# Window attention on eight cores: the transposes of the last tile's probabilities ahead of this tile's subtraction of maxima

## The chip, the cores and the metric

The kernel runs on the 8 cores of one Trainium2 chip. Each core works alone on one half of one of the four images; no core waits for another. The metric is the device time in microseconds (us) of the slowest core, as the median of several runs.

## The reference, cut to what matters

The input is normalised by groups of channels over the whole image, rolled by four pixels and cut into windows of 8 x 8 pixels. In each window 64 queries attend to 16 keys, which are the maxima of 2 x 2 pixels. There are 6 heads of 32 channels, a relative bias, and a mask for the windows that the roll has wrapped around. The input is added to the result.

```python
q = (xq @ Wq + bq)          # 64 queries of a window
k = (xd @ Wk + bk)          # 16 keys: maxima of 2 x 2 pixels
v = (xd @ Wv + bv)
attn = einsum(q * scale, k) + bias
attn = where(mask, -inf, attn)
probs = softmax(attn, axis=-1)
out = einsum(probs, v) @ Wo + bo
x = x + out                 # the attention's input is groupnorm(x)
```

## The kernel before, in words

**Two phases.** For the first 170 us or so a core streams the image through VectorE for the statistics of the group norm. Then it computes 64 tiles; a tile is 8 windows, 512 queries and 128 keys. All that follows concerns these tiles.

**Folding.** The kernel never forms q. It folds Wq into the keys (`folded_key`) and Wo into the values (`folded_value`), so that the scores are the tokens times the folded keys, and the output is the probabilities times the folded values. Values and probabilities are kept as an f16 high part and an f16 low part.

**The order is written out by hand.** Each engine has a program of its own in which one loop over `j` takes a step of several tiles at a time, and semaphores connect the programs. There is no scheduler. In step `j` TensorE (the loop at L897) does, in this order: the second half of the attention of tile j-3; the scores of tile j (`score`); the folded keys of j+1 (`fold_keys`, which waits until VectorE has finished the low folded values of tile j, semaphore `v_fv`, and then frees ScalarE to copy them); keys and values of j+2 (`keys_values`); the subtraction of this tile's maxima (`subtract_maxima`, L834); the transposes of the last tile's probabilities (`transpose_probs`, L839); the folded values of j+1 (`fold_values`, which waits for ScalarE's copy of the folded keys, `a_fk`); the first half of the attention of j-2; and the bias of the next scores (`score_bias`, which waits for the exponentials `a_exp` and for ScalarE's copy `a_kv`).

**The two steps at issue.** `subtract_maxima(j)` is one matmul of 384 columns that takes VectorE's row maxima `top` off the scores in PSUM; it waits for `v_max`, and its semaphore `p_sub` releases ScalarE's exponentials (`exps`, L690). A matmul in `keys_values` of the same step already waits for the same maxima. `transpose_probs(j - 1)` is four transposes of 128 x 96 that put the scaled probabilities into PSUM. It waits for two things: `g_probs`, GpSimd's scaling of the probabilities of tile j-1 (L364), and `v_p`, VectorE's low part of the probabilities of tile j-2 (`pl`, L577), which reads the PSUM that the transposes overwrite. Its semaphore `p_t` releases ScalarE's high part (`ph`, L697), a later entry of ScalarE's program.

**What follows the exponentials.** On ScalarE, in program order: the folded keys (L676), the exponentials (L690), the copy of keys and values (L669), the high folded values (L684), `ph` (L697), and the high keys. On VectorE: the sums of the exponentials (L566), their reciprocal (L573), the low folded values (L554, released by ScalarE's high ones), the output (L583), the next maxima (L560), `pl` (L577) and the pooling of a later tile (L472, L481), which releases GpSimd. At the end, in the step of the last tile (j = 63), there are neither folded keys nor keys and values to compute, so `subtract_maxima` stands right behind the scores.

In a row of the profile, L721 and L730 are the helpers through which TensorE's matmuls are recorded, so the operands tell them apart: `ps<-top,minus_ident` is the subtraction, `ps<-ident,scores` (L844) the transposes, `ps<-kv,wq` the folded keys, `ps<-out_bias,ones_pairs` the first matmul of the folded values, and `ps<-bias,two_ident` that of the next scores.

Of the kernel before, what the change touches and what calls it, by code (L numbers as in the profile page):

```python
# [108 lines left out]
def inside(n):  # L109
    return 0 <= n < STEPS  # L110


def attention_kernel(nc, x, stat_source, wkv, wqt, wo, bv, bo, key_bias, rel_bias, masks, out):

    with ExitStack() as ctx:
# [63 lines left out]
        def acc(at, n, rows=slice(0, 128)):  # L179
            return ps[rows, at:at + n]  # L180
# [89 lines left out]
        def _(pool):  # L270
# [76 lines left out]
            def tokens_b(n, half):  # L347
                own, _, cols = halves[half]
                affine(z_b[n % ZS][0:CB, cols], x_buf[n % SLOTS][own, 0:TB], own, 1).then_inc(g_z, 1)
# [367 lines left out]
        def _(pe):  # L717
            def mm(o, left, right, start=False, stop=False):


                return nc.tensor.matmul(o, left, right, start=start, stop=stop, skip_group_check=True)  # L721
# [23 lines left out]
            def keys_values(n):  # L745
                k = n % 2
                if n < EARLY:
                    pe.wait_ge(v_low, 2 * n + 2)
                else:
                    pe.wait_ge(g_low, 2 * (n - EARLY) + 2)  # L750
                if n:
                    pe.wait_ge(a_kv, n)
                if n >= 5:
                    pe.wait_ge(v_y, n - 4)
                operand = [(0, kh_a[k]), (0, kl_a[k]), (1, kh_a[k]), (2, k_b[k]), (3, k_b[k])]
                for part in (1, 2, 0):
                    if part == 0 and n >= 2:
                        pe.wait_ge(v_max, n - 1)
                    cols = slice(128 * part, 128 * part + 128)
                    o = acc(P_K + 128 * part, KEYS)  # L760

                    first = part == 1 or part == 0 and n < 2
                    for step, (s, t) in enumerate(operand):
                        times = mm_loaded if step == 1 else mm
                        last = times(o, wkv16[:, s, cols], t[:], start=first and step == 0,
                                     stop=part == 1 and step == 4)
                    if part != 1:
                        last = mm(o, key_bias16[:, cols], ones_rows[:], stop=True)
                last.then_inc(p_kv, 1)
# [13 lines left out]
            def fold_keys(n):  # L783

                pe.wait_ge(a_kv, n + 1)
                if n:
                    pe.wait_ge(v_fv, 2 * n)
                for part in range(2):
                    for h in TURNS[0]:
                        folded_key(n, h, part)  # L790

                for h in TURNS[1]:
                    folded_value(n, h)
                for part in range(2):
                    for h in TURNS[1]:
                        last = folded_key(n, h, part)
                last.then_inc(p_fk, 1)

            def fold_values(n):

                pe.wait_ge(a_fk, n + 1)
                if n == 0:
                    pe.wait_ge(s_bias, 16 * 8)
                rows = head_rows(BIASED, CB)
                mm(acc(value_columns(BIASED), C), ones_pairs[rows], out_bias[rows], start=True)
                for h in TURNS[0]:
                    last = folded_value(n, h)
                last.then_inc(p_fv, 1)

            def score_bias(n):  # L810
                if n:
                    pe.wait_ge(a_exp, n)

                pe.wait_ge(a_kv, min(n + 2, STEPS))
                o = of_scores()
                mm(o, two_ident[:], bias16[:, None, :].to_broadcast([128, WH, HK]), start=True)
                if n >= STEPS - BLOCKS:
                    mm(o, mask_left[:], masks16[:, 0:1].to_broadcast([128, WH, HK]))
                if n % BLOCKS == BLOCKS - 1:
                    mm(o[:, WH - 1, :], mask_left_last[:], masks16[:, 1])  # L820

            def score(n):
                k = n % ZS
                pe.wait_ge(g_z, 3 * n + 3)
                pe.wait_ge(a_fk, n + 1)
                o = of_scores()
                for part, (z, rows) in enumerate(((z_a[k], 128), (z_b[k], ZB))):
                    for w in (0, 4, 1, 5, 2, 6, 3, 7):
                        p = slice(NQ * (w // WH), NQ * (w // WH) + NQ)
                        last = mm(o[p, w % WH, :], z[0:rows, NQ * w:NQ * w + NQ],  # L830
                                  folded_k[n % 2][0:rows, :, part, NK * w:NK * w + NK])
                last.then_inc(p_s, 1)

            def subtract_maxima(n):  # L834
                pe.wait_ge(v_max, n + 1)
                mm(acc(P_S, WH * HK).rearrange("p (a n) -> p a n", n=NK), minus_ident[:],
                   top[:, :, None].to_broadcast([128, WH * HEADS, NK]), stop=True).then_inc(p_sub, 1)

            def transpose_probs(n):  # L839
                pe.wait_ge(g_probs, n + 1)  # L840
                if n:
                    pe.wait_ge(v_p, n)
                for g in range(WH):
                    last = nc.tensor.transpose(acc(P_T + 128 * g, 128, slice(0, HK)),  # L844
                                               scores[n % 2][:, g].rearrange("p h n -> p (h n)"), ident[:])
                last.then_inc(p_t, 1)
# [36 lines left out]
            def keep_warm(count, at=P_X):  # L883
                for _ in range(count):
                    mm(acc(at, KV), wkv16[:, 0, 0:CA], wkv16[:, 0], True, True)
# [11 lines left out]
            for j in range(-2, STEPS + 3):  # L897
                if inside(j - 3):
                    attend(j - 3, 1)
                if inside(j):  # L900
                    score(j)
                if inside(j + 1):
                    fold_keys(j + 1)
                if inside(j + 2):
                    keys_values(j + 2)
                if j == -2:
                    keep_warm(WARM_FOLDS, P_T)
                if inside(j):
                    subtract_maxima(j)
                if inside(j - 1):  # L910
                    transpose_probs(j - 1)
                if inside(j + 1):
                    fold_values(j + 1)
                if inside(j - 2):
                    attend(j - 2, 0)
                if inside(j + 1):
                    score_bias(j + 1)
# [77 lines left out]
```

## Time and profile before

| | us |
|---|---|
| Time, median of 3 runs | 584.19 (582.93 to 585.88) |
| The profiled execution's own time | 584.38 |
| Its span on the slowest core (core 5) | 582.7 |
| Spans of the eight cores | 577.5 to 582.7 |
| TensorE's matmuls busy | 412.8 (71%) |
| VectorE busy | 471.4 (81%) |
| ScalarE busy | 287.6 (49%) |
| GpSimd busy | 337.7 (58%) |

The shares mix the two phases. In the first, VectorE and the DMAs work and TensorE idles; in the second TensorE is busy in nearly every slice. All rows are of core 5. The granted TensorE clock is 0.990 to 0.995 of full speed on all eight cores.

### The profile page before, as it was taken

To read this page: it belongs to the slowest core of one execution; us is meant where nothing else is said; L and a number is where in the kernel's file an instruction comes from. 1 tells how busy PE (TensorE), PEld (TensorE's weight loads), DVE (VectorE), ACT (ScalarE), POOL (GpSimd) and SP (SyncE) were. 2 spreads that over 40 slices of the span, in tenths; PEclk is the share of its full clock that TensorE was granted. 3 is DMA by queue.
4 is the path that set the end of the run, shared out by engine and by line. 5 is a ranking of instruction groups with operands and counts; after the bars stand their busy time and mean duration, and the time that the engine had idled before them with its cause. 6 is when DMAs were issued, how large, how long until landed. Compare 5 with 4: busy or idle time off the path is not lost.

```text
span 582.7 us, 21014 instructions; the slowest of 8 cores (577.5 to 582.7 us)
## 1 busy us (share of the span) xinstructions
PE 412.8 (71%) x9046; PEld 343.3 (59%) x7830; DVE 471.4 (81%) x810; ACT 287.6 (49%) x580; POOL 337.7 (58%) x608
## 2 busy tenths in 40 slices
PE   0000000000377999999999999999999999999995
PEld 0000000000146788888888888888888887888874
DVE  2689987888884788888888888888888888888856
ACT  1000000000025776776767767767777677677662
POOL 7000000000026788878888888888888887888841
PEclk9999999999997999999999999999999999999999
DMA  8999999999913687999989988989999989888656
GB/s 231 335 344 339 343 336 335 340 340 337 344 66 70 161 225 206 229 246 225 227 208 247 211 230 228 224 222 233 219 233 235 243 221 208 241 226 227 183 160 190
DMA packets 82005, 140.80 MB, mean 242 GB/s; under 512 B 9586, under 2 KB 59124, under 8 KB 75764
## 3 DMA queue, kind: packets, MB, share of 16 engines
q1 hardware_dynamic: 80784, 138.45, 85.4%
q8 instruction: 67, 1.10, 1.0%
q10 hardware_dynamic: 1124, 1.01, 0.7%
q14 instruction: 30, 0.25, 0.2%
HBM read 76.50 MB, written 25.17 MB: 174 GB/s over the span
## 4 chain that ended last, share of the span: by engine, by line
PE 61%; SPq 3%; ACT 2%; DVE 1%; issue 1%; DMA 1%; POOL 0%; DVEq 0%; ACTq 0%; POOLq 0%
PE ps L721 52%; PE ps L730 5%; PE ps L844 4%; SPq L236 2%; DMA vw<-folded_v 1%; DVE folded_v L554 1%; ACT folded_v L684 1%; ACT folded_k L676 1%; SPq L227 1%; ACT scores L690 0%; SPq L247 0%; POOL scores L364 0%; ACT kv L669 0%; DVE pl L577 0%; DVE x_buf L583 0%
## 5 line engine op out<-in xcount | busy, mean ns | idle before, releaser
L522 DVE BATCH_NORM_STATS2 stats<-stat_x 128x6 f32<-128x512 f32 x192 | 117.2, 678 | 32.2 <-DMA stat_x<-stat_source 32.0
L676 ACT ACTIVATE folded_k<-ps 128x1024 f32<-128x1024 f32 (+1 forms) x128 | 96.9, 809 | 93.5 <-PE ps L721 93.5
L554 DVE TENSOR_TENSOR folded_v<-ps,folded_v 128x768 f16<-128x768 f32 (+1 forms) x128 | 91.0, 753 | 23.1 <-ACT folded_v L684 23.1
L721 PEld LDWEIGHTS ps<-ph,vw 96*128 96x128 f16 (+1 forms) x2048 | 77.4, 104 | 27.4 <-issue 26.1
L721 PE MATMUL ps<-ph,vw 96*128 96x64 f16 (+1 forms) x2048 | 91.7, 196 | 1.2 <-DVE pl L577 1.0
L721 PE MATMUL ps<-wkv 128*128 128x384 f16 x56 | 11.6, 363 | 111.3 <-DVE stats L522 111.3
L368 POOL TENSOR_TENSOR rstd<-spread,power 128x2 f32<-128x2 f32 x1 | 0.8, 843 | 152.9 <-DVE spread L537 152.9
L730 PE MATMUL ps<-pl,vw 96*128 96x64 f16 (+1 forms) x1024 | 82.2, 193 | 0.0
L644 ACT ACTIVATE kh_a<-pooled,shift,rstd 128x128 f16<-128x128 f32 x2 | 1.0, 498 | 161.6 <-DVE shift L542 161.6
L684 ACT ACTIVATE folded_v<-ps 128x768 f16<-128x768 f32 (+1 forms) x128 | 76.4, 650 | 1.7 <-DMA vw<-folded_v 0.8
L721 PE MATMUL ps<-kv,wq 32*128 32x128 f32 x1536 | 75.3, 290 | 1.8 <-DVE folded_v L554 1.7
L721 PEld LDWEIGHTS ps<-wkv 128*128 128x128 f16 x56 | 5.9, 111 | 116.5 <-DVE stats L522 112.4
L323 POOL TENSOR_SCALAR z_b<-x_buf,rstd,shift 64x256 f32<-64x256 f32 x128 | 71.6, 559 | 0.4 <-POOL z_b L323 0.2
L721 PE MATMUL ps<-wo,kv 32*128 32x192 f32 x768 | 70.9, 353 | 0.0
L721 PEld LDWEIGHTS ps<-kv,wq 32*128 32x128 f32 x1536 | 63.1, 188 | 10.1 <-issue 2.8
L566 DVE TENSOR_REDUCE total<-scores 128x24 f32<-128x384 f32 x64 | 35.4, 553 | 41.1 <-ACT scores L690 41.1
L364 POOL TENSOR_TENSOR scores<-scores,inverse 128x384 f32<-128x384 f32 x64 | 53.7, 839 | 18.3 <-DVE inverse L573 13.6
L721 PE MATMUL ps<-kh_a,wkv 128*128 128x128 f16 x384 | 61.6, 222 | 0.9 <-DVE k_b L506 0.9
L583 DVE SCALAR_TENSOR_TENSOR x_buf<-ps,x_buf 128x768 f32<-128x768 f32 (+1 forms) x65 | 60.7, 936 | 0.9 <-PE ps L721 0.9
L355 POOL TENSOR_TENSOR kl_a<-pooled_a,kh_a 128x128 f16<-128x128 f32 x62 | 53.3, 859 | 5.7 <-ACT k_b L663 1.0
L323 POOL TENSOR_SCALAR pooled_b<-pooled,rstd,shift 64x64 f32<-64x64 f32 x124 | 48.7, 393 | 12.2 <-POOL z_b L323 12.1
L721 PE MATMUL ps<-folded_k,z_a 128*64 128x96 f32 x1024 | 55.3, 250 | 0.0
(105 smaller groups left out, 990.2 us busy)
## 6 DMA issues: line engine op xcount, KB each, us to landing
stat_x<-stat_source SPq DMA_DIRECT2D x48, 1024.0 KB, 22.3
vw<-folded_v SPq DMA_DIRECT2D x384, 96.0 KB, 3.7
x_buf<-x SPq DMA_DIRECT2D x64, 384.0 KB, 5.8
y<-x_buf SPq DMA_DIRECT2D x63, 384.0 KB, 4.4
wkv<-Wkv ACTq DMA_DIRECT2D x1, 384.0 KB, 12.8
wq<-Wqt ACTq DMA_DIRECT2D x1, 256.0 KB, 16.8
y<-x_buf SPq DMA_DIRECT2D x1, 256.0 KB, 2.2
wo<-Wo ACTq DMA_DIRECT2D x1, 192.0 KB, 8.0
```

The source lines that it names most:

```text
L323: return nc.gpsimd.tensor_scalar(to, given, rstd[rows, column:column + 1], shift[rows, column:column + 1], ALU.mult, ALU.add)
L355: nc.gpsimd.tensor_tensor(kl_a[k][:], pooled_a[k][:], kh_a[k][:], ALU.subtract).then_inc(g_low, 1)
L364: nc.gpsimd.tensor_tensor(flat, flat, inverse[:, :, None].to_broadcast([128, WH * HEADS, NK]), ALU.mult).then_inc(g_probs, 1)
L522: last = nc.vector.bn_stats(stats[span][:, at:at + 6], stat_x[k][:, BN * b:BN * b + BN])
L554: nc.vector.tensor_tensor(t[:, heads, 1], view, t[:, heads, 0], ALU.subtract).then_inc(v_fv, 1)
L566: nc.vector.tensor_reduce(total[:], scores[n % 2][:].rearrange("p g h n -> p (g h) n"), AX.X, ALU.add).then_inc(v_sum, 1)
L583: return nc.vector.scalar_tensor_tensor(x_buf[k][:, cols], acc(at, TX)[:, cols], 1.0 / UP, x_buf[k][:, cols], ALU.mult, ALU.add)
L676: last = nc.scalar.activation(to, given, ACT.Copy)
L684: nc.scalar.activation(folded_v[n % 2][:, heads, 0], view, ACT.Copy).then_inc(a_fv, 1)
L721: return nc.tensor.matmul(o, left, right, start=start, stop=stop, skip_group_check=True)
L730: return nc.tensor.add_instruction(mybir.InstMatmult(name=nc.get_next_instruction_name(), engine=mybir.EngineType.PE, ins=[nc.tensor.lower ...
L844: last = nc.tensor.transpose(acc(P_T + 128 * g, 128, slice(0, HK)), scores[n % 2][:, g].rearrange("p h n -> p (h n)"), ident[:])
```

## The change

In TensorE's loop two calls trade places. Each keeps its own waits and its own semaphore.

```diff
@@ -905,10 +905,10 @@
                     keys_values(j + 2)
                 if j == -2:
                     keep_warm(WARM_FOLDS, P_T)
+                if inside(j - 1):
+                    transpose_probs(j - 1)
                 if inside(j):
                     subtract_maxima(j)
-                if inside(j - 1):
-                    transpose_probs(j - 1)
                 if inside(j + 1):
                     fold_values(j + 1)
                 if inside(j - 2):
```

Only TensorE's program differs. This is the piece of its difference in the middle of the run, between the end of the keys and values (`ones_rows,key_bias`) and the folded values; what a row waits for stands in brackets:

```order
 L721 MATMUL ps<-ones_rows,key_bias 128x128
-L721 MATMUL ps<-top,minus_ident 128x384 [waits v_max]
-L844 MATMUL ps<-ident,scores 96x128 [waits v_p,g_probs]
-L844 MATMUL ps<-ident,scores 96x128 x3
+L844 MATMUL ps<-ident,scores 96x128 [waits v_p,g_probs]
+L844 MATMUL ps<-ident,scores 96x128 x3
+L721 MATMUL ps<-top,minus_ident 128x384 [waits v_max]
 L721 MATMUL ps<-out_bias,ones_pairs 128x192 [waits a_fk]
```

The four transposes, with their waits for VectorE and GpSimd, now stand ahead of the one matmul that ScalarE's exponentials wait for; what stands behind the pair is as before.

The last piece of the difference is the step of the last tile, where the pair follows the scores (`folded_k,z_b`) and the attention (`ph,vw`) comes behind it:

```order
 L721 MATMUL ps<-folded_k,z_b 64x96 x8
-L721 MATMUL ps<-top,minus_ident 128x384 [waits v_max]
-L844 MATMUL ps<-ident,scores 96x128 [waits v_p,g_probs]
-L844 MATMUL ps<-ident,scores 96x128 x3
+L844 MATMUL ps<-ident,scores 96x128 [waits v_p,g_probs]
+L844 MATMUL ps<-ident,scores 96x128 x3
+L721 MATMUL ps<-top,minus_ident 128x384 [waits v_max]
 L721 MATMUL ps<-ph,vw 128x64 [waits v_y,s_vw1,v_p]
```

Here the transposes now stand between the scores and the wait for this tile's maxima, where nothing stood before.

## Rows read from the trace of the kernel before

**Rows 1.** the page's chain that ended last, share of the span by engine

```profile
PE 61%; SPq 3%; ACT 2%; DVE 1%; issue 1%; DMA 1%; POOL 0%; DVEq 0%; ACTq 0%; POOLq 0%
```

**Rows 2.** busy us by stretch (instructions), PE clock, DMA share, GB/s

```profile
206.00:560.00 354.00, 352.99 (x8041) 298.90 (x6952) 302.13 (x514) 253.20 (x513) 297.62 (x516) 1.00 0.90 224
```

**Rows 3.** waits: who for whom: us, times, longest us

```profile
PEld ps L721 <- ACT folded_k L676: 16.8, 63, 2.9
...
PE ps L721 <- DVE folded_v L554: 1.7, 4, 0.6
```

**Rows 4.** timeline, one tile, TensorE: start us, us, engine line op [idle <-releaser]

```profile
385.37 0.63 PEld L721 LDWEIGHTS ps<-kv,wq 32*128 32x128 f32 x18
...
387.37 0.10 PEld L721 LDWEIGHTS ps<-top,minus_ident 128*128 128x128 bf16 x1
...
387.42 0.33 PE L721 MATMUL ps<-top,minus_ident 128*128 128x384 bf16 x1
387.42 0.51 PEld L844 LDWEIGHTS ps<-ident,scores 128*96 128x96 f32 x4
387.58 0.60 PE L844 MATMUL ps<-ident,scores 128*96 128x128 f32 x4
...
388.14 0.09 PEld L721 LDWEIGHTS ps<-out_bias,ones_pairs 32*128 32x128 f16 x1 [0.21 <-ACT folded_k L676]
...
389.37 0.10 PEld L721 LDWEIGHTS ps<-bias,two_ident 128*128 128x128 f16 x1
```

**Rows 5.** same timeline, the other engines

```profile
383.56 1.42 DVE L554 TENSOR_TENSOR folded_v<-ps,folded_v 128x768 f16<-128x768 f32 x2 [0.28 <-ACT folded_v L684]
...
385.81 0.84 POOL L364 TENSOR_TENSOR scores<-scores,inverse 128x384 f32<-128x384 f32 x1
...
386.22 0.68 DVE L577 TENSOR_TENSOR pl<-ps,ph 96x512 f16<-96x512 f32 x1
...
386.58 1.51 ACT L676 ACTIVATE folded_k<-ps 128x1024 f32<-128x1024 f32 x2 [1.34 <-PE ps L721]
...
387.98 0.50 ACT L690 ACTIVATE scores<-ps 128x384 f32<-128x384 f32 x1
...
388.35 0.51 ACT L669 ACTIVATE kv<-ps 128x384 f32<-128x384 f32 x1
...
389.68 1.42 DVE L554 TENSOR_TENSOR folded_v<-ps,folded_v 128x768 f16<-128x768 f32 x2 [0.28 <-ACT folded_v L684]
```

**Rows 6.** instructions of TensorE by line: busy us, mean ns, idle before

```profile
L844 PE MATMUL ps<-ident,scores 128*96 128x128 f32 x256 | 38.5, 273 | 0.6 <-POOL scores L364 0.5
```

**Rows 7.** chain that ended last, same tile: start us, us on the chain, what

```profile
387.75 0.44 PE ps L844 x4
```

**Rows 8.** timeline of the second tile, where TensorE still waits, TensorE's matmuls

```profile
190.24 0.33 PE L721 MATMUL ps<-top,minus_ident 128*128 128x384 bf16 x1
...
194.06 0.82 PE L721 MATMUL ps<-kv,wq 32*128 32x128 f32 x18 [0.46 <-DVE folded_v L554]
```

**Rows 9.** same stretch, TensorE's weight loads

```profile
194.03 0.66 PEld L721 LDWEIGHTS ps<-kv,wq 32*128 32x128 f32 x18 [0.61 <-issue]
```

**Rows 10.** same stretch, ScalarE

```profile
190.78 0.50 ACT L690 ACTIVATE scores<-ps 128x384 f32<-128x384 f32 x1
```

**Rows 11.** same stretch, VectorE

```profile
192.49 1.42 DVE L554 TENSOR_TENSOR folded_v<-ps,folded_v 128x768 f16<-128x768 f32 x2 [0.28 <-ACT folded_v L684]
```

**Rows 12.** timeline of the last two tiles, TensorE

```profile
565.95 0.34 PE L721 MATMUL ps<-top,minus_ident 128*128 128x384 bf16 x1
...
571.92 0.34 PE L721 MATMUL ps<-top,minus_ident 128*128 128x384 bf16 x1 [0.66 <-DVE top L560]
```

**Rows 13.** timeline of the last two tiles, ScalarE

```profile
567.46 0.50 ACT L690 ACTIVATE scores<-ps 128x384 f32<-128x384 f32 x1
...
572.30 0.49 ACT L690 ACTIVATE scores<-ps 128x384 f32<-128x384 f32 x1 [2.29 <-PE ps L721]
```

**Rows 14.** timeline of the end, all engines

```profile
572.88 0.19 PE L721 MATMUL ps<-ph,vw 96*128 96x64 f16 x1 [0.18 <-DVE x_buf L583]
```

## Prediction, made before the changed kernel ran

> **What bounds the kernel now.** I read the views in this order: the page's chain, the busy time by stretch, the waits, then one tile of the timeline engine by engine, with the first and the last tiles beside it. The chain runs over TensorE for 61% of the span, and the other engines have 2% or less each [rows 1]; what is missing is the start, where the statistics stream. In the stretch of the tiles TensorE has a matmul running for 352.99 of 354.00 us, at a granted clock of 1.00, its 2.4 GHz level, while VectorE is busy for 302.13 and ScalarE for 253.20 [rows 2]. TensorE waits seldom: its weight loads wait for ScalarE's folded keys once in each tile, 16.8 us over 63 times, mostly under cover of running matmuls, and its matmuls wait for VectorE's low folded values only 4 times in the run, 1.7 us together [rows 3]. So moving two pieces of TensorE's work past each other saves nothing by itself: their sum stays. What can change is who receives a result later, and whether that reaches back to TensorE.
>
> **Where the two pieces lie.** In an ordinary tile the subtraction's matmul starts at 387.42, its weights having been loaded at 387.37, and the first transpose starts at 387.58 [rows 4]. So the subtraction holds the array for 0.16 us. The four transposes show a mean of 273 ns each [rows 6], but the four together last 0.60 from the first start to the last end [rows 4], so they start (0.60 - 0.27) / 3 = 0.11 apart, and the chain gives them 0.44 in all [rows 7]. Next come the folded values, whose weights are loaded at 388.14, released by ScalarE's folded keys, which end at 386.58 + 1.51 = 388.09 [rows 4, 5].
>
> **Part 1: the transposes come earlier, by the subtraction's 0.16.** Who gains? ScalarE's `ph` comes after the exponentials, the copy of keys and values and the high folded values in its program, and waits for nothing of TensorE in an ordinary tile. The gain is 0. The transposes need the scaled probabilities, ready at 385.81 + 0.84 = 386.65, and `pl`, ready at 386.22 + 0.68 = 386.90 [rows 5]; their weight load would now stand at 387.37 [rows 4], so neither is late today. The cost is 0 as well.
>
> **Part 2: the subtraction comes later, by the transposes' 0.44.** It starts at 387.42 + 0.44 = 387.86. From the start of this matmul to ScalarE's exponentials takes 0.38 where nothing else holds ScalarE, at the last tile (571.92 to 572.30) [rows 12, 13]. That gives exponentials at 388.24 in place of 387.98 [rows 5]: they were held by ScalarE's own folded keys, which hid part of the distance. The delay is d = **0.26**. It is not more than 0.33 if the subtraction must also wait for all four weight loads of the transposes, which last 0.51 in a row [rows 4] (0.51 + 0.38 - 0.56), and not less than 0.26 - 0.05 = 0.21 if 0.05 of the 0.44 is an effect of the neighbours. Below nothing it can't go, since the order of the matmuls is fixed. I take 0.26, since the row of the chain is for these four transposes in this very place. On TensorE itself the pair still ends by 387.58 + 0.44 = 388.02, ahead of the load at 388.14, so the folded values are not late.
>
> **Where the delay goes.** ScalarE passes it on to the copy of keys and values (388.35, ends 388.86) [rows 5], which the bias of the next scores needs at 389.37 [rows 4]: 0.51 of distance today, 0.25 left, and no cost. Behind it stand the high folded values, and behind those VectorE's low folded values, which wait for ScalarE for 0.28 before each tile and end at 389.68 + 1.42 = 391.10 [rows 5]. They pass it on whole, to 391.36. ScalarE idles 1.34 before its next folded keys [rows 5], so it carries no delay into the next tile by itself. VectorE's and GpSimd's later work shifts by the same d. The one consumer that is close is TensorE's folded keys of the next tile.
>
> **The margin.** Today their weight load stands 385.37 - (383.56 + 1.42) = 0.39 behind the end of the low folded values [rows 4, 5]. Where TensorE does wait for them, in the second tile, the same distance is 194.03 - (192.49 + 1.42) = 0.12 [rows 9, 11]; that is what the signal needs. The margin is 0.39 - 0.12 = **0.27**, against d = 0.26. By these rows the change just fits, with 0.01 to spare, and an ordinary tile keeps its 6.12 us (383.56 to 389.68) [rows 5].
>
> **The terms.** (a) Second tile (step 1), where TensorE already waits 0.46 for the low folded values [rows 8]: the subtraction moves from 190.24 to 190.68, the exponentials from 190.78 to 191.06 [rows 8, 10], and TensorE's next folded keys by the same 0.28. Cost +0.3, since all later work starts from there. (b) Some 60 ordinary tiles: 0.01 of margin each, cost 0. (c) Of the 4 waits for low folded values [rows 3] two come ahead of the first swapped pair and one is (a); the fourth is a hitch in mid-run that so far used up the margin before it cost anything. It would cost up to 0.26 more: +0.3. (d) Last tile (step 63): the transposes fall into the 0.66 that TensorE waits for the maxima [rows 12]. They take 0.44, so the subtraction still starts at 571.92. The attention behind them waits for VectorE's output anyway (0.18 at 572.88) [rows 14], so nothing is gained: 0. (e) Step 62: the subtraction at 565.95 has 1.51 until the exponentials at 567.46 [rows 12, 13], so 0.44 is hidden. The sum is +0.3 + 0.3 = +0.6 on the profiled execution's 584.38 (span 582.7, 1.7 around it), or 585.0. That execution lies 0.2 above the median of the runs, so the forecast is 584.19 + 0.6 = **584.8**.
>
> **The page that speaks against the change.** The rows say that a transpose lasts 273 ns while the next starts after 0.11. The Trainium skill, "TensorE: Matmul & The Clock Gate", Part 4, gives a transpose some 275 ns in a kernel. By this rule the trace agrees on the duration; read as time for which each holds the array, it would make the case below.
>
> **The rivals.**
> 1. *The folded keys become the new wait (slower).* Place: the load at 385.37 in each ordinary tile. It decides from d = 0.27 on, and each 0.01 above that costs 60 x 0.01 = 0.6 us, since the loop from folded keys over subtraction, exponentials and low folded values then sets the tile. With d = 0.33 from the four weight loads it is 60 x 0.06 = 3.6, and with (a) and (c) +4.2: 588.4. For it: the margin is 0.01 by rows of two decimals. Against it: weight loads lie under running matmuls here. Chance 0.13.
> 2. *The wait for `pl` ahead of the subtraction (slower).* The subtraction is now queued behind the transposes' wait for VectorE. With the shift `pl` ends at 387.16, 0.21 ahead of the load at 387.37 [rows 4, 5]; less the 0.12 of a signal 0.09 is left. If the signal takes 0.05 beyond that, the tile grows by it: 60 x 0.05 = 3.0, or 587.8. Chance 0.03.
> 3. *Each transpose holds the array for its 273 ns.* Then the pair takes 4 x 0.27 = 1.09 ahead of the subtraction, d is 1.09 + 0.38 - 0.56 = 0.91, and (0.91 - 0.27) x 60 = 38 us come on top: 623. The 0.44 of the chain speaks against it. Chance 0.01.
> 4. *The end gains.* If the attention of step 63 weren't held by VectorE's output, the 0.44 of the transposes would come off: 584.8 - 0.4 = 584.4. Chance 0.06.
> 5. *Something is gained in each tile*, for example by less contention between VectorE and GpSimd, whose work shifts against TensorE's. TensorE has 1 us of idle time in 354 [rows 2], so I see no room for it. Chance 0.02, at 581 or below.
>
> **How the numbers follow.** The forecast itself has 0.75. The range goes from 583.0, as far below 584.8 as the runs of before lay around their median and a little more, up to 588.4, the first rival's time with its bound; what lies outside are a larger d, rivals 3 and 5, and an unlucky set of runs. A difference of 0.5%, about 2.9 us, is what a measurement of this kernel can tell from no change. Rivals 1 and 3 and the larger part of 2 are slower by more than that, rival 4 and the forecast are within it: slower 0.16, same 0.81, faster 0.03.
>
> **What would show it.** In the changed profile, in an ordinary tile: transposes first, the subtraction's matmul 0.44 behind the first of them; exponentials starting 0.38 after the subtraction, no longer joined to ScalarE's folded keys; the load of the folded keys about 0.13 behind the end of the low folded values in place of 0.39; the tile still 6.12 to 6.13 us. Waits of TensorE for `folded_v` in dozens of tiles, with 6.16 to 6.20 us for a tile, would prove rival 1; idle time ahead of the transposes put down to `pl` rival 2. The forecast is wrong in its size if the subtraction starts more than 0.45 later than now, or if the 0.12 of the signal isn't the same in an ordinary tile.

## The result and the profile after

| | before | after |
|---|---|---|
| Median of 20 runs each, us | 584.38 | 585.91 |
| Lowest run | 581.76 | 583.75 |
| Ratio, with its 95% interval | | 1.0034 (1.0019 to 1.0048) |
| Profiled execution's own time | 584.38 | 586.99 |
| Its span on the slowest core | 582.7 (core 5) | 585.2 (core 1) |

The ratio is 2.0 us (1.1 to 2.8) slower, and the forecast was 0.6 slower. The time lies in the range and the change is within 0.5%; but the difference is real, and three times the size predicted. A second run of the same comparison (`after_again`, below) gave 1.0036. In some executions one half of the chip is disturbed and the time is some per cent longer; the ratios leave these out, and so do the medians given for the four runs with traded waits.

The page's chain and the waits, which answer to [rows 1] and [rows 3]:

```profile
PE 61%; issue 2%; SPq 2%; ACT 2%; DVE 2%; DMA 1%; POOL 0%; DVEq 0%; ACTq 0%; POOLq 0%
```

```profile
PEld ps L721 <- ACT folded_k L676: 21.2, 63, 2.3
...
PE ps L721 <- issue: 4.6, 6, 2.0
...
PE ps L721 <- DVE folded_v L554: 1.5, 5, 0.5
```

TensorE waits for VectorE's low folded values 5 times, where it was 4; rival 1 would have made it dozens. What is new is the middle row: 6 waits, 4.6 us, for nothing that the profile shows ("issue"). On core 5 of before that row has one wait of 0.5.

The middle stretch (busy us by engine with instructions, granted clock, DMA share, GB/s), against [rows 2]:

```profile
206.00:560.00 354.00, 348.49 (x7886) 291.76 (x6813) 294.80 (x503) 249.77 (x506) 288.14 (x507) 1.00 0.89 219
```

The clock is the same, but TensorE has 5.5 us without a matmul, where it had 1.0. Is it every tile, or a few? An ordinary tile first: TensorE, against [rows 4].

```profile
384.93 0.64 PEld L721 LDWEIGHTS ps<-kv,wq 32*128 32x128 f32 x18
...
386.93 0.40 PEld L844 LDWEIGHTS ps<-ident,scores 128*96 128x96 f32 x4
386.98 0.60 PE L844 MATMUL ps<-ident,scores 128*96 128x128 f32 x4
...
387.42 0.33 PE L721 MATMUL ps<-top,minus_ident 128*128 128x384 bf16 x1
387.70 0.09 PEld L721 LDWEIGHTS ps<-out_bias,ones_pairs 32*128 32x128 f16 x1 [0.29 <-ACT folded_k L676]
```

The same tile on VectorE and ScalarE, against [rows 5]:

```profile
383.26 1.42 DVE L554 TENSOR_TENSOR folded_v<-ps,folded_v 128x768 f16<-128x768 f32 x2 [0.20 <-ACT folded_v L684]
...
386.14 1.51 ACT L676 ACTIVATE folded_k<-ps 128x1024 f32<-128x1024 f32 x2 [1.21 <-PE ps L721]
...
387.78 0.49 ACT L690 ACTIVATE scores<-ps 128x384 f32<-128x384 f32 x1
...
388.17 0.49 ACT L669 ACTIVATE kv<-ps 128x384 f32<-128x384 f32 x1
...
388.54 1.20 ACT L684 ACTIVATE folded_v<-ps 128x768 f16<-128x768 f32 x2
...
389.39 1.42 DVE L554 TENSOR_TENSOR folded_v<-ps,folded_v 128x768 f16<-128x768 f32 x2 [0.20 <-ACT folded_v L684]
```

The subtraction starts 387.42 - 386.98 = 0.44 behind the first transpose, as forecast. Counted from the folded keys' load, the exponentials move from 387.98 - 385.37 = 2.61 [rows 4, 5] to 387.78 - 384.93 = 2.85: 0.24 later, where 0.26 was forecast. The tile keeps its 389.39 - 383.26 = 6.13 us. But the load stands 384.93 - (383.26 + 1.42) = 0.25 behind the low folded values, where 0.13 was forecast: only 0.14 of the delay has arrived there.

So an ordinary tile costs nothing. The cost is in a few others. One of them, TensorE's rows and ScalarE's:

```profile
293.64 0.63 PEld L721 LDWEIGHTS ps<-kv,wq 32*128 32x128 f32 x18
...
296.82 0.37 PE L721 MATMUL ps<-kv,wq 32*128 32x128 f32 x1 [2.02 <-issue]
...
297.11 0.23 PEld L721 LDWEIGHTS ps<-kh_a,wkv 128*128 128x128 f16 x2 [2.50 <-issue]
...
297.22 1.02 ACT L676 ACTIVATE folded_k<-ps 128x1024 f32<-128x1024 f32 x1 [3.62 <-PE ps L721]
```

In the midst of the folded keys TensorE stops for 2.02 us. Its matmuls there wait for no semaphore, and ScalarE waits for TensorE, not the other way. What arrives ahead of the restart is a packet of TensorE's own instructions. The page's part on DMA queues (packets, MB, share of 16 engines):

```profile
q8 instruction: 67, 1.10, 1.0%
```

67 packets of 16 KB for TensorE's some 17,260 recorded instructions are some 258 instructions each, about one packet in a tile. The Trainium skill, "Advanced Engine Details and Errata", section "ISA Cache", gives 16 KB and 256 instructions as the unit; by that the trace agrees. In the stop above the packet started at 293.56 and landed at 295.05, and TensorE went on at 296.82.

What a tile takes above its ordinary length I call a **hitch**. Not every hitch is a late packet, but the place at which TensorE goes on tells which are. Number its recorded instructions from 0 in the order of their starts, and take as a gap two matmuls whose starts lie over 0.45 us apart, from 206 to 560. The twelve traces in the upper part of the table below have 197 gaps that end 1.25 to 1.9 us behind a packet's landing. Every one of them ends at place 187 or 188 of a block of 256 instructions; of the 46 other gaps none does. So those 197 are the border between two packets, and I call their cause the **instruction supply**.

Three things are worked out from all eight cores' records of each kernel. **Lead**: the time from the landing of packet k (counted from 0) to the execution of instruction 256 x k + 512, the median of the packets 8 to 59. It is a relative measure, since the border itself lies 68 places sooner. **Late packets**: how many of these packets, 416 over eight cores, landed less than 2.0 us ahead of instruction 256 x k + 444, at the border (the 2.0 was chosen with the traces at hand). **Hitches**: in steps 5 to 60, what tiles take above 6.13 us (6.17 in each fourth), us per core; and how many gaps end 1.25 to 1.9 us behind a packet's landing, over eight cores, out of all gaps.

| kernel | ratio to before (95%) | lead, us | late packets | hitches, us per core | gaps behind a packet |
|---|---|---|---|---|---|
| before |  | 4.58 | 80 | 2.2 | 11 of 15 |
| before_again | 0.9993 (0.9979 to 1.0007) | 4.56 | 78 | 3.6 | 17 of 23 |
| swap_start | 0.9999 (0.9982 to 1.0016) | 4.71 | 60 | 1.3 | 9 of 9 |
| split | 1.0009 (0.9976 to 1.0042) | 4.54 | 75 | 2.7 | 14 of 15 |
| after | 1.0034 (1.0019 to 1.0048) | 4.17 | 99 | 4.1 | 20 of 28 |
| after_again | 1.0036 (1.0020 to 1.0052) | 4.22 | 111 | 4.7 | 25 of 28 |
| swap_middle | 1.0038 (1.0010 to 1.0065) | 4.23 | 107 | 3.5 | 21 of 25 |
| act_delay | 1.0041 (1.0018 to 1.0063) | 4.27 | 96 | 3.8 | 21 of 27 |
| after_waits_bias | 1.0015 (0.9985 to 1.0046) | 4.34 | 106 | 3.9 | 25 of 25 |
| after_waits_fold | 0.9988 (0.9952 to 1.0024) | 4.38 | 80 | 3.3 | 17 of 20 |
| after_waits | 0.9974 (0.9939 to 1.0009) | 4.69 | 53 | 2.5 | 11 of 21 |
| before_waits | 0.9962 (0.9929 to 0.9995) | 4.61 | 47 | 1.6 | 6 of 7 |
| fill_one | 1.0019 (0.9991 to 1.0046) | 4.55 | 94 | 4.9 (above its own 6.10) | 26 of 30 |

A profile is one execution, and hitches vary from one to the next (2.2 and 3.6 for the same kernel). The lead hardly does. The upper four rows have 4.5 to 4.7, the four rows from `after` to `act_delay` 4.2 to 4.3, and the ratios part at the same line, though the interval of `split` reaches across it. From the upper four to the next four the gaps behind a packet go from 51 to 87 and the others from 11 to 21. `fill_one` doesn't fit the lead: it has that of before and the hitches of after. Its late packets, 94, stand with the slower orders. So the lead's median is a poorer sign of the hitches than the packets that land late.

### The profile page after: what moved, and what is told of

Read it like the earlier page. It is cut to its first block, busy times and chain, and to the rows that moved or that the text cites. A ratio compares the mean times of both kernels' runs of the same rounds, so it can differ in the third digit from the quotient of the medians.

```text
span 585.2 us, 21014 instructions; the slowest of 8 cores (577.6 to 585.2 us)
## 1 busy us (share of the span) xinstructions
PE 416.6 (71%) x9046; PEld 342.1 (58%) x7830; DVE 470.9 (80%) x810; ACT 287.5 (49%) x580; POOL 333.7 (57%) x608
## 4 chain that ended last, share of the span: by engine, by line
PE 61%; issue 2%; SPq 2%; ACT 2%; DVE 2%; DMA 1%; POOL 0%; DVEq 0%; ACTq 0%; POOLq 0%
PE ps L721 52%; PE ps L730 5%; PE ps L844 5%; DMA vw<-folded_v 1%; SPq L236 1%; DVE folded_v L554 1%; ACT folded_v L684 1%; ACT folded_k L676 1%; SPq L227 0%; DVE x_buf L583 0%; SPq L247 0%; ACT scores L690 0%; ACT kv L669 0%; POOL scores L364 0%; DVE pl L577 0%
## 5 line engine op out<-in xcount | busy, mean ns | idle before, releaser
L721 PE MATMUL ps<-wkv 128*128 128x384 f16 x56 | 13.8, 418 | 108.3 <-DVE stats L522 108.3
L721 PE MATMUL ps<-folded_k,z_b 65*64 65x96 f32 x1024 | 54.5, 247 | 1.8 <-issue 1.7
```

## The experiments

**The whole change again, and each part of the run alone.** `after_again` is the changed kernel. `swap_start` swaps the two calls in steps 0 to 3 only, `swap_middle` in steps 4 to 60 only:

```diff
+                swapped = 4 <= j < STEPS - 3      # swap_start: j < 4
+                if inside(j - 1) and swapped:
+                    transpose_probs(j - 1)
                 if inside(j):
                     subtract_maxima(j)
-                if inside(j - 1):
+                if inside(j - 1) and not swapped:
                     transpose_probs(j - 1)
```

> The changed kernel once more, as the yardstick on this chip. Two theories of the measured +0.3% to +0.4%. Theory M (margin): an ordinary tile keeps its 6.13 us, the second tile costs 0.14 us, and the rest comes from hitches that ScalarE's and VectorE's side could swallow up to 0.28 us of before and only 0.13 us of now. It expects 1.001 to 1.004 of the kernel before, 6.13 us between the folded keys of two ordinary tiles, and a distance of 0.25 us between the low folded values and the folded keys. Theory C (chance): the +2 us are a draw of hitches that fall on one core or another, and the true cost is the 0.14 us: a ratio of 0.999 to 1.001.

> The two steps trade places in steps 1 to 3 only, where TensorE waits for the low folded values in each tile. Both theories: +0.14 us in the second tile, then the distance of 0.39 us of the kernel before in the ordinary tiles; ratio 1.000. A rival that puts the whole +2 us in the start expects 1.003.

> The two steps trade places in steps 4 to 60 only. Theory M: the start is that of the kernel before, ordinary tiles keep 6.13 us at a distance of 0.25 us, and the ratio is 1.001 to 1.004, nearly all of the change's cost. Theory C: 1.000.

Measured: 1.0036 (586.28 us), 0.9999 (584.67) and 1.0038 (585.87). The start costs too little to be seen; the middle carries the loss. This leaves term (a) only a small part of it. In the traces the time from the folded keys of step 1 to those of step 4 goes, on the cores without a hitch there, from 17.93 to 18.07 us: 0.14 in place of 0.28. From step 4 to step 61 the mean over the cores is 352.3 and 353.6 in the two profiles of before, 351.3 in `swap_start`, and 354.3, 354.8 and 353.6 in after, `after_again` and `swap_middle`. The ordinary tile has 6.13 in all of them, so the difference is hitches. Single traces overlap: `swap_middle` and the second one of before have the same 353.6. Two comparisons with the same ratio speak against theory C, chance. Theory M has the figures right, but most of the added gaps are late packets (36 of 46 in the table), which a smaller margin doesn't explain.

**Is the loop behind the margin real?** `sub_late` puts the subtraction behind the folded values too:

```diff
-                if inside(j):
-                    subtract_maxima(j)
                 if inside(j - 1):
                     transpose_probs(j - 1)
                 if inside(j + 1):
                     fold_values(j + 1)
+                if inside(j):
+                    subtract_maxima(j)
```

> The transposes first, then the folded values, and the subtraction of the maxima only behind these, in all steps. TensorE's work is the same. The subtraction starts some 0.83 us later than in the changed kernel (folded values 0.54, and 0.29 of waiting ahead of them). The margin left in the changed kernel is 0.25 - 0.115 = 0.13 us, so if the loop over exponentials and low folded values is what limits a late subtraction, each of some 58 tiles grows by 0.70 us to 6.83 us, TensorE waits for folded_v in every tile, and the run takes 584.5 + 40 = 625 us. If TensorE's own sum of work set the tile whatever the order, it would stay at 585 us.

Measured: 1.0762 (1.0732 to 1.0791), 628.54 us, against 625. TensorE, ScalarE and VectorE in a tile of it (core 4):

```profile
382.85 1.42 DVE L554 TENSOR_TENSOR folded_v<-ps,folded_v 128x768 f16<-128x768 f32 x2 [0.20 <-ACT folded_v L684]
...
384.39 0.66 PEld L721 LDWEIGHTS ps<-kv,wq 32*128 32x128 f32 x18 [0.15 <-issue]
...
387.72 0.34 PE L721 MATMUL ps<-top,minus_ident 128*128 128x384 bf16 x1
...
388.10 0.49 ACT L690 ACTIVATE scores<-ps 128x384 f32<-128x384 f32 x1 [0.97 <-PE ps L721]
...
389.70 1.42 DVE L554 TENSOR_TENSOR folded_v<-ps,folded_v 128x768 f16<-128x768 f32 x2 [0.19 <-ACT folded_v L684]
...
391.25 0.66 PEld L721 LDWEIGHTS ps<-kv,wq 32*128 32x128 f32 x18
```

The tile takes 391.25 - 384.39 = 6.86, 6.83 was expected, and the load stands 384.39 - 384.27 = 0.12 behind the low folded values in every tile. So the loop of rival 1 exists. It decides once the load stands no more than the signal's 0.12 behind the low folded values, and the change stayed 0.13 short of that. Note the label: the row says "issue", though the load waits for VectorE. A wait with that label isn't always the instruction supply; the distance to its releaser and the place in the block of 256 tell them apart.

**Same kernel, less of the delay, the delay alone, less room.** `before_again` is the kernel before. `split` puts two transposes ahead of the subtraction, with both waits, and two behind it:

```diff
+                if inside(j - 1):
+                    transpose_probs(j - 1, (0, 1))
                 if inside(j):
                     subtract_maxima(j)
                 if inside(j - 1):
-                    transpose_probs(j - 1)
+                    transpose_probs(j - 1, (2, 3))
```

`act_delay` leaves TensorE's order as it was, and ScalarE does something useless ahead of the exponentials, so that they start later (a copy into a spare buffer):

```diff
             def exps(n):
+                nc.scalar.activation(idle[n % 4][:], wkv32[:, 0, 0:160], ACT.Copy)
                 act.wait_ge(p_sub, n + 1)
```

> The kernel before once more, for a second trace of it on eight cores. An instruction packet of TensorE's queue (16 KB, 256 instructions) should land some 4.6 us ahead of the use of its first instruction in the middle, as in the first trace and in the run with only the first steps swapped (4.6 and 4.7), against 4.2 us in the three traces of the swapped order. If those 0.4 us were chance, this trace could as well show 4.2. Ratio 1.000.

> Two of the four transposes ahead of the subtraction, two behind it, in all steps; both waits stay ahead, as in the changed kernel. The subtraction starts 0.22 us later than in the kernel before, the exponentials 0.03 us later, since ScalarE's folded keys hid 0.19 us, and the low folded values not at all. Theory T1 (the cost of the middle comes from the low folded values, and all of VectorE, GpSimd and the DMAs behind them, standing 0.15 us later against TensorE): ratio 1.000, and TensorE's instruction packets land 4.6 us ahead of their use. Theory T2 (it comes from the two waits that now stand first in TensorE's own queue): ratio 1.003 to 1.004 and 4.2 us.

> TensorE's program as before, but ScalarE copies 128 x 160 numbers that nobody needs ahead of each exponential, some 0.25 us by ScalarE's copies of 128 x 128, which start 0.22 us after one another. Exponentials 0.25 us later, low folded values 0.13 to 0.15 us later, the distance to the next folded keys 0.25 us in place of 0.39, an ordinary tile still 6.13 us. T1: ratio 1.003 to 1.004 and instruction packets 4.2 us ahead of their use, though no instruction of TensorE is moved. T2: 1.000 and 4.6 us.

Measured: 0.9993, 1.0009 (585.66 us) and 1.0041 (587.72). The new order with next to no delay costs nothing that can be seen, though the interval of `split` (0.9976 to 1.0042) doesn't exclude the change's cost; the delay without the new order costs what the change does. So T1 is borne out by `act_delay`, with its cost and its lead of 4.27, and T2, which expected no cost there, is refuted. One tile of `act_delay` (core 1; its lines stand 1 or 2 later):

```profile
386.14 1.42 DVE L555 TENSOR_TENSOR folded_v<-ps,folded_v 128x768 f16<-128x768 f32 x2 [0.19 <-ACT folded_v L685]
...
387.82 0.64 PEld L723 LDWEIGHTS ps<-kv,wq 32*128 32x128 f32 x18
...
389.88 0.33 PE L723 MATMUL ps<-top,minus_ident 128*128 128x384 bf16 x1
...
390.43 0.34 ACT L688 ACTIVATE idle<-wkv 128x160 f32<-128x160 f32 x1
...
390.66 0.49 ACT L692 ACTIVATE scores<-ps 128x384 f32<-128x384 f32 x1
```

The subtraction stands 2.06 behind the load, as in before (387.42 - 385.37 = 2.05 [rows 4]), the exponentials 2.84, as in after. The load is 387.82 - 387.56 = 0.26 behind the low folded values, as in after. So the 0.24 by which the exponentials, and what ScalarE and VectorE do behind them, are late is enough for all of the change's effect.

The same rows answer why the delay shrinks on its way. ScalarE in `before_again` (core 1):

```profile
386.40 0.50 ACT L690 ACTIVATE scores<-ps 128x384 f32<-128x384 f32 x1
...
386.77 0.51 ACT L669 ACTIVATE kv<-ps 128x384 f32<-128x384 f32 x1
...
387.26 1.19 ACT L684 ACTIVATE folded_v<-ps 128x768 f16<-128x768 f32 x2
```

The exponentials are followed by the copy after 0.37, the copy by the high folded values after 0.49. In after both distances are 0.39 and 0.37 (387.78, 388.17, 388.54). So 0.12 of the 0.49 was a wait for something other than ScalarE: the folded values that TensorE makes. The delay of 0.24 uses this up first, and some 0.12 goes on (0.14 measured at the load).

**Is there free time in the tile?** `fill_one` takes before's order and puts the first window of the attention ahead of the folded values, into the 0.12 that seem to be free there [rows 4]:

```diff
                     transpose_probs(j - 1)
+                if inside(j - 2):
+                    attend(j - 2, 0, range(1))
                 if inside(j + 1):
                     fold_values(j + 1)
                 if inside(j - 2):
-                    attend(j - 2, 0)
+                    attend(j - 2, 0, range(1, WB))
```

> The order of before, and the first of the eight windows of the attention's first half (three matmuls, 0.09 us) moved ahead of the folded values, where TensorE's array stands still for 0.12 us in each tile while it waits for ScalarE's folded keys (last transpose starts 0.23 us ahead of the folded values, and takes 0.11). If this gap is real, each of some 60 tiles gets 0.09 us shorter, 6.04 in place of 6.13 us, and the run takes 584 - 5.3 = 579 us, ratio 0.991. If TensorE's pipeline filled the gap already, 1.000.

Measured: 1.0019 (0.9991 to 1.0046), 586.98 us, where 0.991 was expected. A miss.

```profile
382.59 0.64 PEld L721 LDWEIGHTS ps<-kv,wq 32*128 32x128 f32 x18
...
384.81 0.60 PE L844 MATMUL ps<-ident,scores 128*96 128x128 f32 x4
...
385.24 0.19 PE L721 MATMUL ps<-ph,vw 96*128 96x64 f16 x1
...
385.43 0.25 PE L721 MATMUL ps<-out_bias,ones_pairs 32*128 32x192 f16 x1
...
388.69 0.63 PEld L721 LDWEIGHTS ps<-kv,wq 32*128 32x128 f32 x18
```

The folded values start 385.43 - 384.81 = 0.62 behind the transposes, where it was 388.14 - 387.58 = 0.56 [rows 4], and the tile takes 388.69 - 382.59 = 6.10, not 6.04. The window's three matmuls, taken from a longer run of their kind, moved the folded values back by 0.06. How much of a gap ahead of a change of matmul shape can be used, the row of the gap doesn't tell; here the tile got 0.03 shorter, where 0.09 was expected. Even that should have given some 60 x 0.03 = 1.8 us; more hitches than in before took it away (4.9 us per core, 26 of 30 gaps behind a packet), and why they came is open.

**Who asks late for instructions?** The records also show when TensorE's sequencer, which runs ahead of the array, is held by a wait. Where a step waits for two semaphores, the wait that the program writes last becomes an instruction of its own and holds the sequencer; the other rides on the weight load. Worked out from the records, in us after the folded keys' load, four of the six holds of a tile end at:

```
                                       before  after
ahead of the keys and values (v_y)     0.51    0.66
ahead of the transposes (v_p)          1.57    1.72
ahead of the next scores' bias (a_kv)  3.53    3.76
ahead of the next folded keys (v_fv)   5.77    5.92
```

In `split` the third is 3.54 (lead 4.54), in `act_delay` 3.74 (lead 4.27): the lead follows the hold. The test trades the two waits of a step, so that the one that is over earlier holds the sequencer. It is free of any new dependence. `after_waits` has these three trades on top of the changed order, `before_waits` on top of the order of before, `after_waits_bias` and `after_waits_fold` only the first or the second, with the changed order:

```diff
             def score_bias(n):
+                pe.wait_ge(a_kv, min(n + 2, STEPS))
                 if n:
                     pe.wait_ge(a_exp, n)
-                pe.wait_ge(a_kv, min(n + 2, STEPS))
...
             def fold_keys(n):
-                pe.wait_ge(a_kv, n + 1)
                 if n:
                     pe.wait_ge(v_fv, 2 * n)
+                pe.wait_ge(a_kv, n + 1)
...
             def transpose_probs(n):
-                pe.wait_ge(g_probs, n + 1)
                 if n:
                     pe.wait_ge(v_p, n)
+                pe.wait_ge(g_probs, n + 1)
```

> The changed order, and in the bias of the next scores TensorE's two waits trade places in the source. The one written last becomes an instruction of its own that holds TensorE's sequencer; today that is the wait for ScalarE's copy of keys and values, which releases it 3.76 us after the folded keys in the changed order and 3.53 us in the order of before. With the wait for the exponentials there it should be released at 3.38 us. Theory Q: the sequencer asks for its next instruction packet as it passes a packet's border, so a sequencer that is held longer asks later. Q expects the packets in the phase behind (scores, attention) to land earlier again, the median of 4.2 us ahead of use to go to 4.4 or more, and the ratio to fall from 1.0036 to 1.001 to 1.002. Theory D: what counts is when VectorE's and the sync engine's transfers fall in the tile, not the sequencer; D expects 4.2 us and 1.0035 still.

> The changed order, and the two waits ahead of the folded keys trade places in the source, so that the sequencer is held by the copy of keys and values (over for 2 us) and no longer by the low folded values, which release it 0.21 us ahead of the folded keys (0.35 us in the order of before). The low folded values are then waited for by the weight load alone. Q: packets whose border lies in the folded keys land earlier, the hitches at the folded keys get fewer, ratio 1.001 to 1.003. D: 1.0035 and 4.2 us.

> The order of before with the waits traded in three places: ahead of the next scores' bias, of the folded keys and of the transposes. Ordinary tiles stay at 6.13 us, since no engine's work moves. Q: the sequencer runs further ahead, the packets land 4.9 us or more ahead of use in place of 4.6, the hitches for instructions (some 2.5 us per core) are cut by half, and the ratio is 0.996 to 0.998. D: 1.000.

> The changed order with the same three trades. Q: as good as the order of before with them, within 0.001, since what remains of the change is 0.14 us in the second tile; ratio 0.996 to 0.999. D: 1.0035.

Measured: 1.0015 (586.6 us), 0.9988 (584.1), 0.9962 (583.0) and 0.9974 (584.0); before had 585.1 on that chip. The bias trade moved its hold from 3.76 to 3.41, the trade of the folded keys moved theirs from 5.92 to 5.22. Each gave a part of the lead back (4.34 and 4.38; at least 4.4 was expected of the first, so that one missed), and neither is told from no change in time. The three together gave a lead of 4.69, 53 late packets, and a ratio whose upper end, 1.0009, lies below all that the changed kernel showed (1.0019 to 1.0052). The changed kernel itself wasn't run on that chip, but `after_waits_bias`, with the same order, was: against its 586.6 the other two trades bring 2.6 us. So theory D, which expected 1.0035 for all of these, is refuted. Theory Q missed on one more point: `before_waits` was to have a lead of 4.9 or more, and has 4.61, hardly above the 4.58 and 4.56 of before, though its late packets fell from 80 and 78 to 47. A tile of `after_waits` (core 1) shows that nothing else has moved:

```profile
385.80 1.42 DVE L554 TENSOR_TENSOR folded_v<-ps,folded_v 128x768 f16<-128x768 f32 x2 [0.19 <-ACT folded_v L684]
...
387.47 0.64 PEld L721 LDWEIGHTS ps<-kv,wq 32*128 32x128 f32 x18
...
389.96 0.33 PE L721 MATMUL ps<-top,minus_ident 128*128 128x384 bf16 x1
```

The load is 0.25 behind the low folded values and the subtraction 2.49 behind the load, as in after (0.25 and 387.42 - 384.93 = 2.49). The delay is all there; only the wait that holds the sequencer is another, and no loss against before is left to see. But the trades help before as well. With the trades in both, the change costs 0.9974 - 0.9962 = 0.1%, which these intervals can't tell from nothing, nor surely from its 0.34% without them. `before_waits` is the best version: 0.9962 (0.9929 to 0.9995), the only one whose interval lies below 1.

## Why the prediction was right and wrong

**Right.** TensorE's sum is unchanged and the pair's 0.44 sits where it was put. The exponentials are 0.24 later (0.26). The kv copy and the bias behind it cost nothing by way of data, the ordinary tile keeps 6.13. Terms (b), (d) and (e) hold. For (d), the last tiles of after:

```profile
574.01 0.61 PE L844 MATMUL ps<-ident,scores 128*96 128x128 f32 x4
...
574.60 0.34 PE L721 MATMUL ps<-top,minus_ident 128*128 128x384 bf16 x1
...
575.55 0.19 PE L721 MATMUL ps<-ph,vw 96*128 96x64 f16 x1 [0.61 <-DVE x_buf L583]
```

The transposes filled the wait for the maxima, and the attention still waited for VectorE's output, for 0.61 in place of 0.18 [rows 14]: the transposes' 0.44 have only changed places with the wait. From the folded keys of step 61 to those of step 63 it is 12.58 in both kernels. Rival 4 is thereby out.

**Wrong, first step: "They pass it on whole, to 391.36".** The low folded values moved by 0.14, not by 0.26, since ScalarE's high folded values had been waiting 0.12 for TensorE's folded values. The next row of before was there to show it:

```profile
388.84 1.20 ACT L684 ACTIVATE folded_v<-ps 128x768 f16<-128x768 f32 x2
```

It starts 0.49 behind the kv copy (388.35), which itself starts 0.37 behind the exponentials (387.98) [rows 5]; the two distances were never compared. This step mis-sizes term (a), +0.14 in place of +0.28, and the margin left, 0.13 in place of 0.01. It errs toward the slower side, so it hides a part of the next one.

The second tile of after, where (a) lies, on TensorE, ScalarE and VectorE:

```profile
183.21 0.66 PEld L721 LDWEIGHTS ps<-kv,wq 32*128 32x128 f32 x18 [0.61 <-issue]
...
185.73 0.33 PE L721 MATMUL ps<-top,minus_ident 128*128 128x384 bf16 x1
...
186.09 0.49 ACT L690 ACTIVATE scores<-ps 128x384 f32<-128x384 f32 x1
...
187.70 1.42 DVE L554 TENSOR_TENSOR folded_v<-ps,folded_v 128x768 f16<-128x768 f32 x2 [0.20 <-ACT folded_v L684]
...
189.23 0.55 PEld L721 LDWEIGHTS ps<-kv,wq 32*128 32x128 f32 x14 [0.52 <-issue]
```

The next load stands 189.23 - 185.73 = 3.50 behind the subtraction, where it was 194.03 - 190.24 = 3.79 [rows 8, 9]. The subtraction is 0.44 later itself, so the load is 0.15 later: VectorE's end (187.70 + 1.42 = 189.12) releases it, as forecast, and only half of the delay reaches it.

**Wrong, second step: term (c), the hitch in mid-run, at +0.3.** The prediction took the number of hitches as given and asked only what the delay adds to the one that it saw. That one it read rightly, as a wait for the low folded values. It began with a late transfer of `vw`:

```profile
247.43 1.19 ACT L684 ACTIVATE folded_v<-ps 128x768 f16<-128x768 f32 x2 [0.77 <-DMA vw<-folded_v]
...
248.27 1.42 DVE L554 TENSOR_TENSOR folded_v<-ps,folded_v 128x768 f16<-128x768 f32 x2 [1.07 <-ACT folded_v L684]
...
249.81 0.66 PEld L721 LDWEIGHTS ps<-kv,wq 32*128 32x128 f32 x18 [0.58 <-issue]
```

But of the 15 gaps of that trace 11 are of another kind, instruction packets that come late, one of them on the same core (0.55 us of "issue" at 483.68), and for these the sum had no term. The delay makes more of them: 51 gaps behind a packet in the upper four traces of the table, 87 in the next four, while the others go from 11 to 21. All hitches together cost 2.2 and 3.6 us per core in the two profiles of before, 4.1 and 4.7 in those of after. By the table, the means of the four rows from `after` to `act_delay` and of the four above them are (4.1 + 4.7 + 3.5 + 3.8) / 4 = 4.0 and (2.2 + 3.6 + 1.3 + 2.7) / 4 = 2.4: 1.6 us. With the 0.14 of (a) that is 1.7, against the 2.0 (1.1 to 2.8) measured, where the sum had 0.6. The metric is the slowest of eight cores, which may take more than the mean. The 1.0 of idle time in [rows 2] was read as no room for a gain; that it might grow was not asked. The time, 1.1 above the forecast, lies in the range with the help of luck: its upper end was set by rival 1, which didn't happen.

**The rivals.** Rival 1's loop is real (`sub_late`), but the change lies 0.13 short of it. Rival 2's wait shows once, at the next to last tile, where the transposes wait 0.50 for `pl` and the subtraction behind them, under cover of ScalarE's folded keys; it costs nothing. Rival 3 is refuted: the subtraction starts 0.44 behind the first transpose, not 1.09, though a transpose's row lasts 0.27. The Trainium skill, "TensorE: Matmul & The Clock Gate", Part 4, has the same duration; read as time on the array, the measurement decides against it. Of rival 5 nothing was seen. None of them is what happened, a small loss through the instruction supply.

**What is shown and what isn't.** Shown: the loss lies in the middle tiles (`swap_middle`), the delay of ScalarE's and VectorE's work alone is enough for it (`act_delay`), the larger part of the added hitches lies at the borders of TensorE's instruction packets, and with the sequencer's waits traded and the delay left in, the kernel isn't slower than before by more than 0.1% (`after_waits`). Not shown: that the trades take away the change's own cost, since they also make before faster, and that the new order costs nothing without the delay (`split`, whose interval is too wide). Argued only: why holds that end 0.15 to 0.23 later bring a packet 0.4 later. A packet might have to compete with the tile's own transfers (six of 96 KB of `vw`, 384 KB each of `x` and `y`, at a DMA share of 0.89); no run took these away. Which of the three trades matters most is open as well, since the two single ones were inconclusive in time.

## What to carry to other kernels

Where an engine is the bound and its program runs through once without a loop, its instructions are a transfer with a deadline too, so look in its waits for "issue" that grows, and see whether it ends behind a packet of the instruction queue, always at the same place of the packet. Write the wait that is over first last, so that it holds the sequencer; the trades add no work and were worth 0.4% here on the order of before (0.9962, 0.9929 to 0.9995), about what the change cost. And before a delay is passed down an engine's chain, compare each distance in it with the same engine's shortest: what is longer is a wait for somebody else, and absorbs the delay.

## What the runs showed of the hardware

- TensorE stopped for 2.02 us for want of instructions, in a kernel whose DMA engines were 0.89 busy (`after`); of the 28 gaps over 0.45 us in `after_again`, 25 ended 1.25 to 1.9 us behind the landing of a packet.
- All 197 such gaps of twelve traces ended at place 187 or 188 of a block of 256 recorded instructions, and none of the 46 others did: TensorE's instructions came in packets of 256.
- The order in which a program writes two waits decides which of them holds the sequencer: trading them moved the end of a hold from 3.76 to 3.41 and from 5.92 to 5.22 us behind the folded keys, at no other cost.
- A weight load that waits for VectorE starts 0.12 us behind VectorE's end (`sub_late`), and ScalarE starts 0.36 to 0.38 us behind the start of the matmul that releases it (186.09 - 185.73; 388.10 - 387.72).
- Four transposes with rows of 0.27 each take the array for 0.11 each: the subtraction behind them started at 0.44.
